# Row maxima of the first head pairs by three engines instead of one

## The edit

26 of the maxima (16 of pair 0, six and then four of pair 1) are found in another way: the maximum over 1024 keys is taken as the maximum over 512 of `a + relu(b - a)`, where `a` are the scores of the first 512 keys and `b` those of the second. GpSimd writes a copy of minus the first 512 keys for pairs 0 and 1. TensorE puts `b - a` into the second half of the wide tile with two accumulating matmuls and `a` into the first half with one. ScalarE writes the positive part of `b - a` to SBUF, and VectorE adds, scales by minus one and takes the minimum in one instruction over 512 columns. One dummy matmul of 128 columns follows every second of these, and six more stand between the last steps of phase 1.

Beside that, ScalarE instead of VectorE now takes the negative part of q in every chunk (as relu of minus q), and in the last chunk VectorE does the layernorm moments before the residues of q and k.

```diff
+HELPED = ([(0, st) for st in range(TILES)] + [(1, st) for st in range(START)]
+          + [(1, st) for st in range(START + 1, 2 * LEAD - START, 2)])
...
+            def negative_keys(K):
+                wait_alone(pool, loaded[K], LOADS * 16)
+                pool.tensor_scalar(k_minus[:, K, :], k_op[:, K, 0:CH].bitcast(f32), -1.0, None, ALU.mult
+                                   ).then_inc(minus_set, 1)
...  # ScalarE
+                act.activation(q_neg[:, :], q_b[:, :], ACT.Relu, scale=-1.0).then_inc(q_min, 1)
...
-                act.activation(q_exp[:, :], q_neg[:, :], ACT.Exp).then_inc(q_expd, 1)
+                act.activation(q_exp[:, :], q_neg[:, :], ACT.Exp, scale=-1.0).then_inc(q_expd, 1)
+            def rises(start, end):
+                for n in range(start, end):
+                    K, st = HELPED[n // GROUP]
+                    g = n % GROUP
+                    act.wait_ge(b_ready, n + 1)
+                    if n >= 2 * GROUP:
+                        K_before, st_before = HELPED[n // GROUP - 2]
+                        act.wait_ge(a_used, at(2 * TILES, K_before, 2 * st_before + g + 1))
+                    act.activation(rise[:, n // GROUP % 2, g, :], wide[g][:, CH:2 * CH], ACT.Relu).then_inc(risen, 1)
...  # VectorE
-                dve.tensor_scalar(q_neg[:, :], q_b[:, :], 0.0, None, ALU.min).then_inc(q_min, 1)
...
-            def first_maxima(start, end):
+            def helped_maxima(start, end):
                 for n in range(start, end):
-                    row_maxima(0, 0, n // 2, [n % 2])
+                    K, st = HELPED[n // GROUP]
+                    g = n % GROUP
+                    dve.wait_ge(a_ready, at(2 * TILES, K, 2 * st + g + 1))
+                    dve.wait_ge(risen, n + 1)
+                    dve.tensor_tensor_reduce(rise[:, n // GROUP % 2, g, :], wide[g][:, 0:CH],
+                                             rise[:, n // GROUP % 2, g, :], -1.0, 3.0e38, ALU.add, ALU.min,
+                                             m_neg[:, K, g, st:st + 1]).then_inc(a_used, 1)
...
-                do(proj_residues, pair, h, -1)
-                do(proj_moments, pair, h, 0)
+                if isinstance(pair, int) and 2 * pair + h == CHUNKS - 1:
+                    proj_moments(pair, h)
+                    proj_residues(pair, h - 1)
...  # TensorE
+            def helped_scores(start, end, out=None):
+                for n in range(start, end):
...
+                    if n < GROUP * (TILES + START) and n >= GROUP:
+                        pe.wait_ge(risen, n - GROUP + 1)
+                    elif n >= GROUP:
+                        pe.wait_ge(a_used, a_before)
+                    mm(wide[g][:, CH:2 * CH], q, k[:, CH:2 * CH], start=True, stop=False)
+                    mm(wide[g][:, CH:2 * CH], q, k_minus[HALF * g:HALF * g + MAXROW, K, :], start=False, stop=True
+                       ).then_inc(b_ready, 1)
+                    if n >= GROUP:
+                        pe.wait_ge(a_used, a_before)
+                    mm(wide[g][:, 0:CH], q, k[:, 0:CH], start=True, stop=True).then_inc(a_ready, 1)
+                    if out is not None and g == GROUP - 1:
+                        stay_warm(1, out)
...
-            first_scores(4, 8)
+            pe.wait_ge(f1.res, CHUNKS)
+            helped_scores(2, 4, y_b)
+            stay_warm(4, y_b)
             memory_product(*before)
+            helped_scores(4, 6, y_b)
             proj_transpose(*last)
-            first_scores(8, 12)
+            stay_warm(2, y_b)
             proj(*last)
-            first_scores(12, 20)
+            helped_scores(6, 10, y_b)
             memory_product(*last)
-            first_scores(20, 4 * (TILES + 1))
+            helped_scores(10, 2 * (TILES + 1), y_b)
             pe.wait_ge(am_done, CHUNKS)
             pe.wait_ge(v_sb, CHUNKS)
-            first_scores(4 * (TILES + 1), 4 * (TILES + START))
+            helped_scores(2 * (TILES + 1), 2 * (TILES + START), y_b)
```

More of the change, by code:

```diff
@@ L117, in build @@
         k_op = sb("k_op", [P, SLOTS, S], f32r)
+        k_minus = sb("k_minus", [P, 2, CH], f32r)
+        rise = sb("rise", [P, 2, GROUP, CH])
         m_neg = sb("m_neg", [P, 2, GROUP, TILES])
@@ L165, in build @@
         loaded = [sem(f"loaded{s}") for s in range(SLOTS)]
+        minus_set, b_ready, risen = sem("minus_set"), sem("b_ready"), sem("risen")
         a_ready, a_used, m_split, m_turned, m_in = (
@@ L429, in proj_scale @@
                 scale_and_bias(mvb, rstdb, root2, at(4, pair, 2 * h), scale2)
+            def negative_keys(K):
+                wait_alone(pool, loaded[K], LOADS * 16)
+                pool.tensor_scalar(k_minus[:, K, :], k_op[:, K, 0:CH].bitcast(f32), -1.0, None, ALU.mult
+                                   ).then_inc(minus_set, 1)
             def phase1(pair, h):
+                if isinstance(pair, int) and 2 * pair + h == CHUNKS - 1:
+                    negative_keys(0)
                 do(proj_scale, pair, h, -1)
@@ L441, in _ @@
             phase1(CHUNKS // 2, 0)
+            negative_keys(1)
             phase1(CHUNKS // 2, 1)
@@ L589, in proj_second @@
                 act.wait_ge(q_min, at(2, pair, h + 1))
-                act.activation(q_exp[:, :], q_neg[:, :], ACT.Exp).then_inc(q_expd, 1)
+                act.activation(q_exp[:, :], q_neg[:, :], ACT.Exp, scale=-1.0).then_inc(q_expd, 1)
[8 more added lines that the diff above has]
+                    act.activation(rise[:, n // GROUP % 2, g, :], wide[g][:, CH:2 * CH], ACT.Relu).then_inc(risen, 1)
             def phase1(pair, h):
+                c = 2 * pair + h if isinstance(pair, int) else None
                 do(lambda *c: ffn_tanh(f1, *c, 1), pair, h, 0)
@@ L596, in phase1 @@
                 do(proj_normalise, pair, h, -1)
+                if c == CHUNKS:
+                    rises(4, 6)
                 do(lambda *c: ffn_tanh(f1, *c, 0), pair, h, 1)
                 do(proj_xn, pair, h, -1)
+                if c == CHUNKS - 1:
+                    rises(0, 2)
                 do(proj_first, pair, h, -1)
                 do(proj_second, pair, h, -1)
+                if c == CHUNKS - 1:
+                    rises(2, 4)
                 do(lambda *c: ffn_normalise(f1, *c), pair, h, 2)
@@ L604, in _ @@
             phase1(CHUNKS // 2, 0)
+            rises(6, GROUP * (TILES + START))
             def pairs(it, first, last):
@@ L615, in pairs @@
                                            t_b[(4 * i + q) % 3][:, :], ACT.Exp, scale=SM_SCALE).then_inc(p_ready, 1)
+                        if len(tiles_ahead(first, u, i)) > 1:
+                            rises(GROUP * (TILES + START + i), GROUP * (TILES + START + i + 1))
                         if last and u in (1, 2) and i < TPC:
@@ L710, in proj_residues @@
             def proj_residues(pair, h):
-                dve.wait_ge(q1_done, at(2, pair, h + 1))
-                dve.tensor_scalar(q_neg[:, :], q_b[:, :], 0.0, None, ALU.min).then_inc(q_min, 1)
+                dve.wait_ge(q_min, at(2, pair, h + 1))
                 dve.tensor_tensor(q_p[:, h, 1, :].bitcast(f32r), q_b[:, :], q_p[:, h, 0, :], ALU.subtract
@@ L803, in phase1 @@
                 if isinstance(pair, int) and 2 * pair + h == CHUNKS - 1:
-                    first_maxima(0, 2)
+                    helped_maxima(0, 2)
                 if not (isinstance(pair, int) and pair < 0):
@@ L808, in phase1 @@
                 do(lambda *c: ffn_residual(f1, *c), pair, h, 0)
-                do(proj_residues, pair, h, -1)
-                do(proj_moments, pair, h, 0)
+                if isinstance(pair, int) and 2 * pair + h == CHUNKS - 1:
+                    proj_moments(pair, h)
+                    proj_residues(pair, h - 1)
+                else:
+                    do(proj_residues, pair, h, -1)
+                    do(proj_moments, pair, h, 0)
             chunk_loop(dve, phase1)
@@ L815, in _ @@
             proj_elu(*before)
-            first_maxima(2, 4)
+            helped_maxima(2, 4)
             memory_read(*before)
-            first_maxima(4, 6)
+            helped_maxima(4, 6)
             proj_residues(*last)
-            first_maxima(6, 8)
+            helped_maxima(6, 8)
             proj_elu(*last)
-            first_maxima(8, 10)
+            helped_maxima(8, 10)
             memory_read(*last)
-            first_maxima(10, 2 * TILES)
+            helped_maxima(10, 2 * TILES)
             for st in range(START):
-                row_maxima(1, 1, st)
+                helped_maxima(GROUP * (TILES + st), GROUP * (TILES + st + 1))
                 if st == 0:
@@ L843, in pairs @@
                             row_maxima(J + n, (u + n) % 2, st, [1])
-                        for n, st in tiles_ahead(first, u, i)[1:]:
-                            row_maxima(J + n, (u + n) % 2, st)
+                        if len(tiles_ahead(first, u, i)) > 1:
+                            helped_maxima(GROUP * (TILES + START + i), GROUP * (TILES + START + i + 1))
```

(20 more changed lines are left out.)

## The computation

```python
x = x + 0.5 * ffn(layernorm(x))
x = x + attention(layernorm(x))       # below
x = x + 0.5 * ffn(layernorm(x))

# attention: 16 query heads of width 8, in 8 groups of 2 that share keys and values
q, k, v = x @ Wq, x @ Wk, x @ Wv
probs = softmax(einsum('bsnd,btnd->bnst', q4, k4) * scale)      # 1024 x 1024 per head
a_dot = einsum('bnst,btnd->bsnd', probs, v4)
sigma_q = elu(q)
a_mem = (sigma_q @ memory) / (sigma_q @ memory_norm)
out = a_dot * (1 - w) + a_mem * w
```

## Baseline

| what | value |
|---|---|
| median of 3 runs | 867.82 us (863.61 to 868.09) |
| profiled execution, its own time / its span | 863.83 us / 862.0 us |
| TensorE busy (matmul) | 842.4 us, 98% |
| VectorE busy | 764.9 us, 89% |
| ScalarE busy | 644.4 us, 75% |
| GpSimd busy | 246.6 us, 29% |
| granted TensorE clock, mean | 0.98 |
| granted clock, 140 to 160 us | 0.68 |
| granted clock, 160 to 320 us | 1.00 |

### One profiled run, no edit

The page is one execution under the profiler, slowest core; times in us unless marked ns, Lnnn a source line. Parts: engine busy times, 40 slices in busy tenths (PEclk is TensorE's granted clock), DMA queues, the critical chain, the costliest instruction groups (busy, mean ns, idle before and its releaser), DMA issues.

```text
span 862.0 us, 18088 instructions
## 1 busy us (share of the span) xinstructions
PE 842.4 (98%) x7028; PEld 373.0 (43%) x7028; DVE 764.9 (89%) x972; ACT 644.4 (75%) x1247; POOL 246.6 (29%) x563
## 2 busy tenths in 40 slices
PE   7999979999999999999999999999999999999997
PEld 5566644333333333333333333333333333434655
DVE  5788789999999999999999999999999999932675
ACT  3665422788888888888888888888888888987442
POOL 7343320022233332222222222333222233323320
PEclk9999975999999999999999999999999999999999
DMA  3223221010100000000111000000000000000011
GB/s 109 75 89 127 90 100 35 13 35 31 31 27 27 27 28 28 28 28 27 29 34 36 31 31 28 28 27 28 28 27 28 27 30 26 2 3 2 25 37 37
DMA packets 32825, 32.28 MB, mean 37 GB/s; under 512 B 11432, under 2 KB 26600, under 8 KB 32744
## 3 DMA queue, kind: packets, MB, share of 16 engines
q1 hardware_dynamic: 32456, 30.78, 11.5%
q10 hardware_dynamic: 288, 0.39, 0.2%
HBM read 21.73 MB, written 8.39 MB: 35 GB/s over the span
## 4 chain that ended last, share of the span: by engine, by line
PE 94%; DVE 3%; ACT 1%; DMA 0%; POOL 0%; issue 0%; DVEq 0%; ACTq 0%
PE read_b L998 33%; PE bank L985 27%; PE read_b L985 12%; PE wide L887 5%; PE bank L900 5%; PE wide L888 5%; PE wide L950 4%; DVE m_neg L770 2%; PE read_b L914 1%; PE bank L920 1%; PE bank L876 1%; PE bank L907 1%; PE read_b L928 1%; DMA x_n<-x 0%; PE read_b L916 0%; ACT xn_hat L538 0%
## 5 line engine op out<-in xcount | busy, mean ns | idle before, releaser
L770 DVE TENSOR_REDUCE m_neg<-wide 128x1 f32<-128x1024 f32 x512 | 611.5, 1216 | 13.2 <-PE wide L950 12.0
L614 ACT ACTIVATE probs<-bank 128x512 f32<-128x512 f32 x704 | 398.8, 597 | 70.6 <-PE bank L985 30.6
L950 PE MATMUL wide<-k_op,q_op 60*128 60x512 f32 x1024 | 385.9, 460 | 5.4 <-DVE m_neg L770 5.4
L998 PE MATMUL read_b<-probs,v 128*32 128x256 f32 x4096 | 321.2, 391 | 0.1
L985 PE MATMUL bank<-q_op,k_op 64*128 64x512 f32 x704 | 292.8, 451 | 0.1
L614 ACT ACTIVATE probs<-read_b 128x512 f32<-128x512 f32 x320 | 190.4, 595 | 43.5 <-PE read_b L985 30.1
L985 PEld LDWEIGHTS bank<-q_op,k_op 64*128 64x128 f32 x704 | 120.6, 185 | 148.5 <-ACT probs L614 121.6
L950 PEld LDWEIGHTS wide<-k_op,q_op 60*128 60x128 f32 x1024 | 157.6, 189 | 25.1 <-DVE m_neg L770 22.3
L998 PEld LDWEIGHTS read_b<-probs,v 128*32 128x32 f32 x4096 | 84.2, 108 | 170.6 <-ACT probs L614 132.2
L985 PE MATMUL read_b<-q_op,k_op 64*128 64x512 f32 x320 | 143.5, 448 | 0.0
L469 POOL TENSOR_TENSOR r_sum<-o_s,neg 128x16 f32<-128x16 f32 x32 | 93.3, 2915 | 23.2 <-DVE o_s L796 23.2
(11 more groups left out here) (90 smaller groups left out, 426.3 us busy)
## 6 DMA issues: line engine op xcount, KB each, us to landing
q_op<-q_spill SPq DMA_DIRECT2D x64, 128.0 KB
k_op<-k_spill SPq DMA_DIRECT2D x128, 64.0 KB
q_spill<-q_p SPq DMA_DIRECT2D x8, 512.0 KB
q_op<-m_rows SPq DMA_DIRECT2D x248, 4.0 KB
x_n<-x SPq DMA_DIRECT2D x8, 256.0 KB, 2.9
x_r<-x SPq DMA_DIRECT2D x8, 256.0 KB, 3.5
k_spill<-k_p SPq DMA_DIRECT2D x8, 256.0 KB
out<-out_c SPq DMA_DIRECT2D x8, 256.0 KB, 2.3
```

Of the source, the lines that this page charges most:

```text
L614: act.activation(probs[:, i % 2, g, 4 * half:4 * half + 4, :].rearrange("p t s -> p (t s)"), t_b[(4 * i + q) % 3][:, :], ACT.Exp, scale=SM ...
L770: dve.tensor_reduce(m_neg[:, par, g, st:st + 1], wide[g][:, :], AX.X, ALU.max, negate=True).then_inc(a_used, 1)
L950: i = mm(wide[g][:, 512 * half:512 * half + 512], q_op[rows, slot, P * st:P * st + P], k_op[rows, slot, 512 * half:512 * half + 512], star ...
L998: m = mm(pv_b[VPAD * b:VPAD * b + VPAD, CH // 2 * g:CH // 2 * g + CH // 2], v9[:, par, i, :], probs[:, i % 2, g, :, SQ * b:SQ * b + SQ], s ...
```

## Timing with the edit

Faster: a run takes 0.96% less time than it did.

| what | before | after |
|---|---|---|
| median of 4 runs | 867.93 us (863.61 to 868.09) | 857.12 us (856.32 to 858.27) |
| ratio of the two, 95% interval | | 0.9904 (0.9879 to 0.9928) |
| profiled execution, span | 862.0 us | 854.6 us |
| ScalarE busy | 644.4 us, 75% | 661.9 us, 77% |
| VectorE busy | 764.9 us, 89% | 747.4 us, 87% |

The account below looks back on a forecast made before the run. VectorE was taken to bound the stretch between phase 1 and the steady loop. Savings of 9 us on maxima and 1 to 2 us from moments and turn gave 867.8 - 10.8 = 857 us, range 851 to 864.

Parts of the forecast that it names:

- About 1.26 us for a plain maximum, about 0.8 for a helped one.: Between phase 1 and the steady loop: one VectorE reduction costs about 1.26 us, one maximum after the change about 0.8 us.
- a round of 2.3 us for three maxima: With two wide tiles: one matmul, two more, the fill, ScalarE and VectorE in a row make about 2.3 us.
- 20 maxima on the path, 9 us.: Of 26 replaced maxima some 20 stand after the last projection, all on the path: 20 x (1.26 - 0.8) = 9 us.
- 1 to 2 us more from the moments and the turn.: Last chunk's moments done earlier, and pair 0's maxima turned without waiting behind two long reductions, may give 1 to 2 us.
- Phase 1 stays.: Phase 1 keeps its length: the negative part of q on ScalarE ends about when VectorE's did.
- This needs the full clock; at half clock each maximum takes about 1.9 us.: If TensorE stays at half clock, each maximum takes about 1.9 us, total 880 us; slower by over 0.5% had 0.05.

## Review

### Why the prediction was right

The forecast was 857.0 us, 851 to 864; the kernel takes 857.12 us. **The main cause is the one that it named: VectorE bounds the stretch between phase 1 and the steady loop, and its pass is now half as long (689 instead of 1217 ns).** With the 26 maxima computed by plain reductions again and the rest of the change kept, the kernel takes 863.74 us, and 863.54 us when more dummies hold the clock at 1.00; with the split it takes 857.12 and 857.23 us. So with the split the kernel is 6.3 to 6.6 us faster. Not all of this is VectorE's pass: the first of the two kernels with plain maxima also has a lower clock, and in the second the additional dummies put the last q copy later. What the pass gives at the same clock of 1.00 is read from the way between the last q copy and the turn of pair 0's maxima: 19.5 us with plain maxima, 15.4 with the split, so 4.1 us. The rest of the change gives between nothing and 0.4%: those two kernels stand at 0.9972 (0.9959 to 0.9985) and 0.9986 (0.9970 to 1.0002) of the kernel before.

Point by point:

- "About 1.26 us for a plain maximum, about 0.8 for a helped one." Right in size. Before the change four pairs stood 7.66 / 6 = 1.28 us per maximum apart; after it eight passes stood 0.86 us apart. VectorE could go faster: where nothing is waited for, two passes start 0.62 us apart (123.91 and 124.53 us). The working behind the 0.8 was not right: the forecast took a round of 2.3 us for three maxima without saying why a round over two wide tiles yields three; with two it would have come to 1.15 us. The trace has two maxima in 2 x 0.86 = 1.7 us. The round is shorter because its steps overlap: by the diff TensorE may write the next difference as soon as ScalarE has read the last one (at 123.82 us, before VectorE's pass at 123.91). That this round with only two tiles sets the 0.86 is a reading of the chain; no run had more tiles.
- "20 maxima on the path, 9 us." Too large; this is the term that was mis-sized. Only 12 of the 20 stand between the last q copy and the turn of pair 0's maxima, and there 3.9 us were won. At 0.42 us each these 12 would be 5.0; the forecast put at nothing that VectorE now waits 1.1 us for the first of them (the pass at 119.31 us), since ScalarE has its copies of v and an exponential to do before that positive part. Four more fall into the time in which the turned maxima travel by DMA. The four in the loop's first two steps gave nothing that the medians show: with those alone plain again the kernel took 856.99 us. There VectorE waits for scores at a clock of 0.63 to 0.68 and for ScalarE.
- "1 to 2 us more from the moments and the turn." Right in the trace: with the old order of the last chunk the last q copy came 1.45 us later, and the way from the turn to the first probabilities became 0.3 us shorter, 1.8 us together. In the total the old order cost only 0.7 us, inside the spread. What the sum lacks is the rest of the 2.8 us by which that copy came earlier: 0.9 us are the shorter maxima ahead of it (with plain ones it came at 116.96 instead of 116.04 us), and 0.5 us stay open.
- "Phase 1 stays." Right: the q copy of the last but one chunk came at 107.74 us against 107.62.
- "This needs the full clock; at half clock each maximum takes about 1.9 us." The clock did stay at 1.00 up to 135 us, but the need for it was overstated. Without the dummies it was 0.50 to 0.59 from 125 to 135 us, and the helped maxima went on 0.84 us apart in the profiled execution. The three matmuls of a maximum do not stand in a row, as the 1.9 us had them: TensorE works for one tile while ScalarE and VectorE work on the other, and matmuls of the two heads ran side by side, so that at a clock of 0.50 the maxima's scores followed each other 0.96 us apart. That kernel took 855.78 us in that execution and 859.2 to 859.3 us in three others; what the dummies are worth is therefore not settled.

That 857.0 was met to 0.1 us is partly luck. The forecast saving was 10.8 us from a median of 867.8 us; in 26 further runs the kernel before had medians of 864.96 and 865.08 us, and the ratios (0.9904, and 0.9918 in the repetition) make the saving 7.1 to 8.3 us. In the two traces it is 7.4 us: the forecast had 5 us too much for the maxima on the path and did not count 1.8 us (0.9 of the maxima ahead of the last q copy, the open 0.5, and 0.4 between the first and the last probabilities). Most of the rest was made up by a median of 867.8 us that lies nearly 3 us above the two later ones.

One detail of the new instruction agrees with the Trainium skill. The Trainium skill, page "VectorE: DVE Perf Modes", section "Two Vector instructions with no wait between them", says that an operation that writes out its accumulator is two instructions, the main one and an accumulator read. The trace shows both, 689 and 83 ns.

### What to carry to other kernels

When one engine's long pass bounds a stretch and others idle, a maximum over two halves can be split as a + relu(b - a): TensorE makes the difference by accumulating, ScalarE takes the positive part, and the bounding engine reads half as many columns. Count as saved only those passes that the next step waits for: here 12 of 20 did, and those behind a TensorE at half clock gave nothing that the medians show. Before a clock effect is credited, run the old form at the full clock: here it took 863.54 us, and 863.74 at half clock. Then look where the dummies that hold the clock stand: in the traces those ahead of the last projection cost about what the clock gave back (1.5 against 1.3 us).

### What the runs showed of the hardware

- After the change the granted clock fell once, after an idle time of TensorE of 0.9 us for the DMA of the turned maxima: it was 0.68 and 0.63 in the two stretches of 5 us behind it, with TensorE busy 4.39 and 5.00 us of 5; it was back at 1.00 from 145 us.
- With plain maxima the kernel took 863.74 us with the clock at 0.50 to 0.58 between 120 and 135 us, and 863.54 us with dummies that held it at 1.00. In the profiled executions the full clock made the way from the last q copy to the end of the turn 1.3 us shorter (19.5 instead of 20.9), and the dummies put that copy 1.5 us later (118.46 instead of 116.96 us). Two score matmuls at half clock took 1.23 us in the chain, about as long as the reduction of 1.22 us that runs beside them.
- GpSimd's multiplication of 128 x 512 keys by -1 took 1511 ns; VectorE's one-input operation over as many columns in the kernel before, the negative part of q, took 691 ns. The Trainium skill, page "GPSIMD Engine Reference", section "4.1 Engine selection", has GpSimd's one-input operations roughly at line rate. Measured against VectorE's operation it is slower by a factor of 2.2 here; the two differ also in that VectorE's reads PSUM and writes fp32, GpSimd's reads SBUF and writes fp32r. It cost nothing, since the copy for pair 1 was ready at 117 us and used from about 128 us.
